# A two-layer graph convolution: register loops over node chunks replaced by written-out chunks

### What is the reference?

```python
h = relu(layernorm(x))
norm = -dinv[src] * dinv[dst]                      # dinv = rsqrt(out-degree)
def conv(h, W0, W1, b):
    tx = segment_sum(h[src] * norm[:, None], dst)  # gather and sum over edges
    return h @ W0 + tx @ W1 + b
h = leaky_relu(layernorm(conv(h, W1_0, W1_1, b1)) * gamma + beta)
out = x + conv(h, W2_0, W2_1, b2)
```

### What does the change do?

All engines first read the flag, and branch over a general program of its own to the two layers, whose 53 chunks are written out. Waits have constants, and several are dropped or merged. Indices and local targets are read where they lie instead of being copied. In layer 1 the selection matrices of all slots are made a chunk ahead, and TensorE waits for a whole chunk's selection matrices ahead of its first slot.

```diff
-        def chunks_of(engine, step):
-            step(0, 0, 0)
-            step(1, 1, 0)
-            with engine.Fori(0, NC // 2 - 2) as k:
-                step(2 * k + 2, 0, k + 1)
-                step(2 * k + 3, 1, k + 1)
-            for i in range(NC - 3, NC):
+        def chunks_of(step):
+            for i in range(NC):
                 step(i, i % 2, i // 2)
...
# GpSimd
-            def gather_chunk(L, i, u):
-                n = L * NC + i
-                pool.wait_ge(s_idxc, n + 1)
-                for c in range(slots_of(i)):
-                    if c % GW == 0:
-                        pool.wait_ge(s_slot, slot_no(L, i) + c + GW)
-                        pool.sem_inc(s_pass, 1)
-                    nc.gpsimd.indirect_dma_start(
...
-                        in_offset=bass.IndirectOffsetOnAxis(ap=idx_now[:, u, c:c + 1].bitcast(U32), axis=0),
-                    ).then_inc(s_gath[u][c], 16)
-                with pool.If(bad["pool"] > 0):
...
+            def layer(L):
+                if L == 1:
+                    pool.wait_ge(s_tab1, 16 * (NC + 1))
+                for i in range(NC):
+                    u = i % 2
+                    for c in range(slots_of(i)):
+                        if c % GW == 0 and (L or i >= 2):
+                            pool.wait_ge(s_slot, summed(L, i - 2, c + GW - 1))
+                        n = i * SLOTS + c
+                        nc.gpsimd.indirect_dma_start(
+                            out=rows[u][:, c, 0:RW if L == 0 else D], out_offset=None, in_=table[L][:, :],
+                            in_offset=bass.IndirectOffsetOnAxis(ap=idx_all[:, n:n + 1].bitcast(U32), axis=0),
+                        ).then_inc(s_gath[u][c], 16)
...
+            with pool.If(bad > 0):
+                general(0)
+                general(1)
+            with pool.If(bad < 1):
+                layer(0)
+                layer(1)
...
# ScalarE, at the end of a chunk
-                    if at_most(i, NC - 3):
-                        for c in range(SLOTS):
-                            if c not in SPLIT:
-                                act.wait_ge(s_gath[u][c], 16 * (use_no(L, u, h, c) + 1))
-                        copy_idx(L, i + 2, u)
...
# VectorE, in a chunk
-                    if more:
-                        copy_loc(L, i + 1, 1 - u)
                     next_hots(0, 3)
                     lows(6, 7)
-                    next_hots(3, 4)
+                    next_hots(3, 5)
                     lows(7, 8)
-                    full_hots(L, i, u, h, (11, 12, 13))
-                    next_hots(4, 10)
+                    factor_hots(L, i, u, h, (11, 12, 13))
+                    next_hots(5, 10)
                     lows(8, 9)
                     next_hots(10, SLOTS)
-                    general(L, i)
...
# TensorE, slots of a chunk
+                        if c == 0:
+                            pe.wait_ge(s_hot, split_no(L, i, splits_of(i)[-1]) + 1)
+                            if L:
+                                pe.wait_ge(s_full, full_no(L, i, max(f for f in FULL if f < slots_of(i))) + 1)
                         if c in SPLIT:
                             a = SPLIT.index(c)
-                            pe.wait_ge(s_hot, split_no(L, i, c) + 1)
                             pe.wait_ge(s_high, split_no(L, i, c) + 1)
...
                         else:
-                            pe.wait_ge(s_gath[u][c], 16 * (use_no(L, u, h, c) + 1))
-                            pe.wait_ge(s_full, full_no(L, i, c) + 1)
+                            if L:
+                                pe.wait_ge(s_gath[u][c], 16 * (use_no(L, u, h, c) + 1))
+                            else:
+                                pe.wait_ge(s_full, full_no(L, i, c) + 1)
```

More of the change, by code:

```diff
@@ L78, in gnn_kernel @@
     assert NT * TR == N and EP * EC == E and HC * HT == EC and HC % 2 == 0 and HT % 2 == 1
-    assert NC % 2 == 1 and NS % NB == 0 and SLOTS % GW == 0
+    assert NC % 2 == 1 and NS % NB == 0 and NS == 9 and SLOTS % GW == 0
     assert (NC - 2) * STRIDE + CAP < E and E - CAP_LAST < (NC - 2) * STRIDE + CAP and STATIC * (NC - 2) + P >= N - LAST
@@ L115, in gnn_kernel @@
         assert at_own + 7 == ROOMS and at_rooms + ROOMS * D + RW >= NT * D
-        high = [sb(f"high{a}", [P, D], F32R)[:, :] for a in range(NBUF)]
-        low = [sb(f"low{a}", [P, D], F32R)[:, :] for a in range(NBUF)]
+        high = [sb(f"high{a}", [P, D], F32R)[:, :] for a in range(NS)]
+        low = [sb(f"low{a}", [P, D], F32R)[:, :] for a in range(NS)]
         hots = sb("hots", [P, 2 * NS * P], F32R)
@@ L236, in gnn_kernel @@
                                                   sem("gen_slot_summed"))
+        s_gload, s_gtx, s_gtxs, s_gt2, s_gownT = (sem("gen_own_in"), sem("gen_tx_in_psum"), sem("gen_txs_ready"),
+                                                  sem("gen_ownT_in_psum"), sem("gen_ownT_ready"))
+        s_gt1, s_gtxT, s_gd, s_gepi = (sem("gen_txT_in_psum"), sem("gen_txT_ready"), sem("gen_dense_in_psum"),
+                                       sem("gen_epilogue_steps"))
+        s_gvar, s_gstd, s_gh1, s_gslope = (sem("gen_var_ready"), sem("gen_std_ready"), sem("gen_h1_ready"),
+                                           sem("gen_sloped_ready"))
+        s_gfin, s_gout = sem("gen_chunk_ready"), sem("gen_chunk_out")
         block = ctx.enter_context(nc.Block())
@@ L245, in split_no, with splits_of, summed @@
             return L * ((NC - 1) * NS + len(SPLIT_LAST)) + i * NS + SPLIT.index(c)
-        def is_last(i):
-            return isinstance(i, int) and i == NC - 1
+        def splits_of(i):
+            return SPLIT_LAST if i == NC - 1 else SPLIT
         def slots_of(i):
-            return SLOTS_LAST if is_last(i) else SLOTS
+            return SLOTS_LAST if i == NC - 1 else SLOTS
         def slot_no(L, i):
             return L * ((NC - 1) * SLOTS + SLOTS_LAST) + i * SLOTS
[L257 to L264, removed]
+        def summed(L, i, c):
+            if i < 0:
+                L, i = L - 1, i + NC
+            return slot_no(L, i) + min(c, slots_of(i) - 1) + 1
         def full_no(L, i, c):
@@ L361, in store_chunk @@
             def store_chunk(array, i, s):
-                if isinstance(i, int) and i == NC - 1:
+                if i == NC - 1:
                     sp.dma_start(array[N - LAST:N, :], stage[P - LAST:P, :]).then_inc(s, 16)
@@ L369, in _, with general @@
             sp.wait_ge(s_tab, 2 * 16 * (NG - 1))
-            for L in range(2):
+            def general(L):
+                if L == 0:
+                    for target, array in ((bias1, b1), (gam, gamma), (bet, beta), (bias2, b2)):
+                        sp.dma_start(target, array.partition_broadcast(P)).then_inc(s_vec, 16)
+                    for k, w in enumerate((W20, W21)):
+                        sp.dma_start(weights[1][k], w.rearrange("(k p) n -> p k n", p=P)).then_inc(s_w[1], 16)
+                with sp.Fori(0, NC) as i:
+                    n = L * NC + i
+                    sp.wait_ge(s_gout, 16 * (n + 1))
+                    first = first_node(i)
+                    sp.dma_start(own[0], table[L][bass.ds(first, P), 0:D]).then_inc(s_gload, 16)
+                    if L == 0:
+                        sp.dma_start(scal[:, bass.ds(i * NSC, NSC)],
+                                     node_scales[bass.ds(first, P), :]).then_inc(s_gload, 16)
+                    else:
+                        sp.dma_start(xin[0], x[bass.ds(first, P), :]).then_inc(s_gload, 16)
+                    sp.wait_ge(s_gfin, n + 2)
+                    sp.dma_start((out if L else table[1])[bass.ds(first, P), :], stage).then_inc(s_gout, 16)
+                sp.wait_ge(s_gout, 16 * ((L + 1) * NC + 1))
+            def layer(L):
                 if L == 1:
@@ L388, in _ @@
                 array, s, s_ready = (out, s_out, s_fin) if L else (table[1], s_tab1, s_hs1)
-                def done(i, u):
-                    if at_most(i, NC - 5):
+                for i in range(NC):
+                    if i <= NC - 5:
                         sp.wait_ge(s_t2, L * NC + i + 3)
-                        load_own(L, i + 4, u)
+                        load_own(L, i + 4, i % 2)
                     sp.wait_ge(s_ready, i + 3)
                     store_chunk(array, i, s)
[L396 to L404, removed]
+                    if L == 1 and i <= NC - 3:
+                        load_residual(i + 2, i % 2)
+            sp.wait_ge(s_flag, 1)
+            bad = sp.value_load(flag_i[0:1, 0:1], min_val=0, max_val=1)
+            with sp.If(bad > 0):
+                general(0)
+                general(1)
+            with sp.If(bad < 1):
+                layer(0)
+                layer(1)
+                sp.wait_ge(s_out, 16 * (NC + 1))
         @block.gpsimd
@@ L411, in _, with general @@
                 nc.gpsimd.memset(rhot[:, u, :, TR:P, :], 0.0).then_inc(s_iota, 1)
-            bad = {}
-            def gather_chunk(L, i, u):
-                n = L * NC + i
```

(221 more changed lines are left out.)

63 lines of the change are left out of this document (27 added, 36 removed).

### What did one profiled run look like?

How to read it: one execution, slowest core, us unless ns; L and a number is a source line. 1 busy time by engine, 2 the same in 40 slices (tenths; PEclk the granted TensorE clock), 3 DMA queues, 4 the chain that set the end, 5 groups by cost and what they waited for, 6 DMA issues and landing times.

```text
span 2165.4 us, 34207 instructions
## 1 busy us (share of the span) xinstructions
PE 1913.4 (88%) x6620; PEld 1026.4 (47%) x6620; DVE 1417.0 (65%) x3307; ACT 1434.5 (66%) x2660; POOL 1500.2 (69%) x1590
## 2 busy tenths in 40 slices
PE   3329999999999999999996999999999999999998
PEld 3314544444544444445443455445454555454544
DVE  9837777777777777777764555555555555555554
ACT  7736777777777777777764666666666666666664
POOL 0047777777777777777755777777777777777774
PEclk9999999999999999999997999999999999999999
DMA  9998888888888888888856888888888888888884
GB/s 214 250 243 274 239 241 239 238 239 240 240 239 236 241 240 239 238 239 240 240 165 188 253 252 251 249 247 253 254 253 252 253 251 246 252 248 253 253 253 149
DMA packets 208669, 518.88 MB, mean 240 GB/s; under 512 B 58135, under 2 KB 58260, under 8 KB 208642
## 3 DMA queue, kind: packets, MB, share of 16 engines
q0 software_dynamic: 126560, 416.43, 65.0%
q1 hardware_dynamic: 81688, 101.76, 15.9%
q10 hardware_dynamic: 394, 0.40, 0.1%
HBM read 477.83 MB, written 40.64 MB: 239 GB/s over the span
## 4 chain that ended last, share of the span: by engine, by line
PE 30%; POOL 24%; issue 13%; ACT 13%; DMA 13%; DVE 3%; SPq 2%; ACTq 1%; POOLq 0%; DVEq 0%
POOL arena L423 24%; PE ps L966 16%; DMA arena<-table,idx_now 11%; PE ps L1055 8%; ACT high L528 3%; ACT ps L528 3%; PE ps L1049 3%; PE ps L1051 3%; ACT arena L556 1%; ACT hots_full L499 1%; ACT high L529 1%; PE ps L961 1%; ACT arena L486 1%; DMA arena<-in_x_dram 1%; ACT arena L505 1%
## 5 line engine op out<-in xcount | busy, mean ns | idle before, releaser
L423 POOL DMA_INDIRECT arena<-table,idx_now x1582 | 1499.5, 948 | 639.5 <-issue 605.3
L1055 PE MATMUL ps<-arena,hots_full 128*128 128x512 f32 x1260 | 612.2, 595 | 0.0
L842 DVE TENSOR_TENSOR low<-arena,ps 128x512 fp32r<-128x512 f32 x476 | 327.4, 688 | 414.1 <-ACT ps L529 367.9
L529 ACT CAST ps<-arena 128x512 fp32r<-128x512 f32 x476 | 280.1, 589 | 373.3 <-DMA arena<-table,idx_now 359.4
L1049 PE MATMUL ps<-high,hots 128*128 128x512 f32 x952 | 514.1, 540 | 4.3 <-ACT high L529 4.3
L838 DVE SCALAR_TENSOR_TENSOR low<-arena,ps 128x512 fp32r<-128x512 f32 x476 | 355.0, 746 | 237.1 <-ACT ps L528 200.9
L528 ACT ACTIVATE ps<-arena 128x512 fp32r<-128x512 f32 x476 | 325.6, 684 | 94.9 <-DMA arena<-table,idx_now 51.8
L1051 PE MATMUL ps<-low,hots 128*128 128x512 f32 x952 | 376.8, 396 | 0.0
L528 ACT ACTIVATE high<-arena 128x512 fp32r<-128x512 f32 x476 | 338.1, 710 | 0.0
L1055 PEld LDWEIGHTS ps<-arena,hots_full 128*128 128x128 f32 x1260 | 223.6, 191 | 160.1 <-issue 148.5
L529 ACT CAST high<-arena 128x512 fp32r<-128x512 f32 x476 | 292.4, 614 | 0.0
(11 more groups left out here) (112 smaller groups left out, 1243.1 us busy)
## 6 DMA issues: line engine op xcount, KB each, us to landing
arena<-table SPq DMA_DIRECT2D x106, 256.0 KB, 3.7
arena<-table,idx_now POOLq DMA_INDIRECT x1582, 3.8
arena<-in_x_dram SPq DMA_DIRECT2D x53, 256.0 KB, 5.0
table<-arena SPq DMA_DIRECT2D x52, 256.0 KB, 4.0
out_dram<-arena SPq DMA_DIRECT2D x52, 256.0 KB, 3.9
table<-arena SPq DMA_DIRECT2D x10, 1120.0 KB
arena<-in_x_dram SPq DMA_DIRECT2D x9, 1120.0 KB
w_all<-in_L_gnn_W_dram SPq DMA_DIRECT2D x2, 1024.0 KB, 10.8
```

What stands on the lines that cost most here:

```text
L423: nc.gpsimd.indirect_dma_start(out=rows[u][:, c, 0:RW if L == 0 else D], out_offset=None, in_=table[L][:, :], in_offset=bass.IndirectOffse ...
L529: return nc.scalar.copy(to, rows[u][:, c, 0:D])
L842: nc.vector.tensor_tensor(low[a % NBUF], rows[u][:, c, 0:D], high_ps[a % NB][:, :], ALU.subtract).then_inc(s_low, 1)
L1055: last = nc.tensor.matmul(tx_ps[u][:, :], hot, rows[u][:, c, 0:D], start=c == 0, stop=c == slots_of(i) - 1)
```

### How fast was the old version?

| what | value |
|---|---|
| time, median of 3 runs | 2158.92 us (2156.76 to 2159.95) |
| profiled execution's own time | 2167.24 us |
| its span | 2165.4 us |
| TensorE matmul busy | 1913.4 us (88%) |
| GpSimd busy | 1500.2 us (69%) |
| ScalarE, VectorE busy | 1434.5 us (66%), 1417.0 us (65%) |
| mean rate of the DMA engines | 240 GB/s |

### What was expected?

GpSimd's indirect gathers were taken to bound the kernel: 128.2 + 989.8 + 32.2 + 989.1 + 26.1 = 2165.4 us of span, expected to stay. It predicted 2159 us, no change that can be told; range 2152 to 2169.

### What happened to the run time?

New time over old: 1.0404, so slower.

The changed kernel takes 2246.79 us (median of eight runs; 2244.94 to 2248.88) against 2158.97 us for the kernel before, also in eight: a ratio of 1.0404, 95% interval 1.0393 to 1.0415. Its profiled execution has a span of 2247.7 us, 82.3 more than before.

The account below looks back on a forecast made before the run.

Parts of the forecast that it names:

- Nothing holds the gathers up, so their step and both streams stay: GpSimd's 791 indirect gathers per layer: steps of 1.253 and 1.252 us stay, and so do streams of 989.8 and 989.1 us.
- The 32.2 us between the layers are a chain of TensorE, ScalarE and VectorE work that the change keeps: Between layer 0's last gather and layer 1's first: 32.2 us expected to stay, with one microsecond less allowed for tail work saved.
- TensorE's new wait costs up to a microsecond per chunk, and its idle share takes it up: TensorE, chunk's first matmul waiting for all selection matrices: up to a microsecond per chunk, absorbed by about 1.4 us idle.
- The slower case: Instruction starvation or TensorE's wait outrunning its idle share: 0.3 us on each of 105 chunks, about 2190 us; slower: 0.20.
- a shortage of instructions: Straight code starving an engine of instructions, one of two ways to the slower case of about 2190 us; slower: 0.20.
- The copies, register arithmetic and branches are off the path: Per-chunk work removed: GpSimd's index copy was never late, 3.7 us over twelve gathers, so the gather step stays.

### Why was the prediction wrong?

**The cause of the measured time.** The kernel went from 2158.97 to 2246.79 us because the change moved one wait of VectorE to an earlier place. For nine of a chunk's 15 slots VectorE makes a "low part", and each of them waited until TensorE had summed the slot of the previous chunk whose buffer it overwrites. The change merges these waits: the fifth low part no longer waits for its own slot (6) but for slot 14, the last, `summed(L, i - 1, SPLIT[NS - 1])`, a line that the diff, cut to loops, copies and TensorE's waits, does not show. Behind it in VectorE's program stands the second half of layer 0's layer norm, whose result ScalarE needs before it reaches the copies that TensorE's transposes and dense products wait for, and those come ahead of TensorE's next slot 14. One turn of that circle takes 20.13 us, and 21.04 us where TensorE's clock fell for a while, against 18.8 us for a chunk's gathers. With that wait alone put into the kernel before, loops and all, it took 2248.79 us; with the wait moved behind the layer norm in the changed kernel 2159.58 us; with the wait kept and the layer norm moved ahead of it 2159.07 us.

**Nothing holds the gathers up, so their step and both streams stay.** The reading of the kernel before is right, and the step did stay 1.25 us. The step that failed is the conclusion that layer 0's stream keeps its 989.8 us: it took 1060.4. A stream that never waits shows that the other engines are fast enough, not by how much. GpSimd waits for row buffers that TensorE frees; with TensorE's turn at least 1.3 us longer than the gathers, the lead of the gathers was used up after some eleven chunks, and the stream then stopped for up to 1.5 us at a time.

**The 32.2 us between the layers are a chain of TensorE, ScalarE and VectorE work that the change keeps.** They became 49.8 us. For this stretch the prediction says it, and for the chunks it takes it for granted without a reason: the same work, so the same time. The instructions were kept, their waits were not, and of all merged waits only TensorE's was priced. The copy of local targets, counted as work saved, had carried VectorE's wait for the same slot 14 at a later place, where it took 6.3 us in all; the change dropped the copy and asked for that slot ahead of the layer norm instead.

**TensorE's new wait costs up to a microsecond per chunk, and its idle share takes it up.** That it costs nothing in the end is right: with it in place but VectorE's wait moved, the time of before came back, and with it put back to each slot the changed kernel still took 2251.72 us in one run. The size was too high: where VectorE's wait was moved, no matmul waits for a selection matrix, and weight loads do so for 0.5 us in the whole kernel. The slower case was forecast at about 2190 us, from this wait or from a shortage of instructions; neither was the cause.

**The copies, register arithmetic and branches are off the path.** Right. With all of them gone and the early wait moved, the kernel took 2159.58 us against 2159.89: ratio 1.000, 0.999 to 1.001. About 9,500 executed instructions fewer (24,709 for 34,207) were worth nothing; GpSimd sets the pace with 1.25 us per gather in both.

**How the 88.2 us of layer 0 divide.** The time from the first gather of layer 0 to the first of layer 1 grew from 1022.0 to 1110.2 us. Of the 50 turns of the circle from 175.7 to 1200.2 us, 30 took about 20.13 us with a granted clock of 1.00 and 20 took about 21.04 us with 0.92. So the circle at full clock is worth 50 times 1.33 = 66.5 us over the gathers' 18.8, and the lower clock 20 times 0.91 = 18.2 us by estimate from this pairing; the sum is 84.7, and the other 3.5 us are not placed. No run separated the two, and both were gone where the wait was moved.

The trace shows why one late wait stops so much: VectorE had the reciprocal's operand at 479.48 us and started it at 484.60, behind the waiting low part. The Trainium skill, TensorE: Matmul & The Clock Gate, section "Architectural detail: the array is 16× 32×32, not 1× 128×128", says that the queues of ScalarE and VectorE are strictly first in, first out. The trace agrees, with these 5.1 us.

### What carries over to other kernels?

A merged wait has to stand ahead of the first use that any of its conditions guards, and there it makes everything behind it wait for the last of them. So merge only conditions that come true at about the same time, and leave the late one where it is first needed: list what follows a wait in the same engine's program, and follow that to the engine which is waited for. An instruction that is taken out may have carried a wait that others relied on; see where that wait goes. When a change alters waits, price every one of them on every engine, and walk the circle of dependences once round for a chunk; its length is the chunk time as soon as it is longer than what the engine that sets the pace needs. That nothing waits on the engine that sets the pace says only that there is slack; how much there is has to be read from the circle.

### What did the runs show of the hardware?

Written-out code was neither starved nor faster. With the wait moved and all else written out, the queues that carry instructions moved 1.50 MB where they had moved 0.29, at 0.2% of the DMA engines' time, and the steps of GpSimd, 0.95 us busy and 0.30 us of issue, are the same inside a register loop, behind one, and in written-out code. The Trainium skill, Runtime: NRT & Kernel Launch, section "Instruction fetch mechanics", says that a long program is streamed in while it runs, mostly hidden, and that branches break this and make full unrolling preferable. Here the first half holds, and unrolling gained nothing in this kernel: its time against that of the loops is the ratio of 1.000 (2159.58 us to 2159.89).

TensorE's clock sometimes fell to the lower of its two levels after the new idle time. In two neighbouring chunks of layer 0 of the changed kernel the engine idled 1.99 and 1.97 us ahead of the transposes; the busy times by stretch (PEclk is the third number from the end) of the first chunk and of the start of the second:

```profile
488.70:504.00 15.30, 14.82 (x46) 7.59 (x47) 10.43 (x26) 10.43 (x18) 10.61 (x12) 1.00 0.83 243
```

```profile
508.80:510.50 1.70, 1.66 (x5) 1.20 (x6) 1.52 (x5) 1.70 (x3) 1.13 (x2) 0.54 0.78 202
510.50:512.00 1.50, 1.50 (x4) 0.83 (x3) 1.38 (x4) 1.50 (x4) 1.15 (x2) 0.50 0.88 270
512.00:514.00 2.00, 2.00 (x7) 1.16 (x6) 2.00 (x8) 2.00 (x4) 1.69 (x2) 0.91 0.87 294
```

After nearly the same idle time the first kept 2.4 GHz and the second ran at 1.2 GHz for some three microseconds. Of 50 such turns of a chunk, 20 had the lower mean clock (0.92) and took 0.91 us longer than the other 30. With the wait moved, the granted clock of layer 0 is 1.00 again.
